# Experts 2 to 7: rows turned by a DRAM round trip and VectorE instead of TensorE

**Profile.** One profiled execution on the slowest core, in us unless ns is written; L12 is line 12 of the kernel. 1 busy time (PEld: TensorE's weight loads), 2 busy tenths in 40 slices (PEclk: granted clock), 3 DMA queues, 4 the chain that ended last, 5 costly groups with the idle time before them and its releaser, 6 DMA issues.

```text
span 1252.2 us, 31121 instructions
## 1 busy us (share of the span) xinstructions
PE 1221.8 (98%) x11916; PEld 981.1 (78%) x11916; DVE 974.7 (78%) x1957; ACT 633.2 (51%) x1814; POOL 404.7 (32%) x477
## 2 busy tenths in 40 slices
PE   8999999999999999999999999999999999999998
PEld 8988677777777778787877878878788876788786
DVE  5649778888887678998998989899887885755563
ACT  4447433433333565554555565564655643755652
POOL 3213354545433102122222222321312231654362
PEclk9999999999999999999999999999999999999999
DMA  8542144443432435656566575684756014654620
GB/s 261 185 142 68 52 149 158 161 147 129 129 103 78 160 96 137 182 126 159 171 163 188 131 196 155 152 213 116 189 139 200 28 60 167 237 171 158 201 79 24
DMA packets 213681, 180.37 MB, mean 144 GB/s; under 512 B 128089, under 2 KB 164977, under 8 KB 213538
## 3 DMA queue, kind: packets, MB, share of 16 engines
q1 hardware_dynamic: 205218, 154.81, 42.9%
q0 software_dynamic: 8320, 23.62, 5.3%
HBM read 111.50 MB, written 70.39 MB: 145 GB/s over the span
## 4 chain that ended last, share of the span: by engine, by line
PE 77%; DVE 10%; ACT 5%; DMA 4%; issue 2%; SPq 1%; POOL 0%; DVEq 0%; POOLq 0%; ACTq 0%
PE bank L71 19%; PE bank L73 17%; PE bank L72 17%; PE bank L2455 5%; PE bank L2483 4%; PE bank L2439 2%; PE bank L2470 2%; PE bank L1306 2%; PE bank L1276 2%; ACT b_prob L1704 1%; DMA b_pt<-main_probs 1%; DMA main_probs<-b_prob 1%; DMA raw<-in_L_xattn_Wkv_dram 1%; DVE b_prob L1941 1%; PE bank L1250 1%
## 5 line engine op out<-in xcount | busy, mean ns | idle before, releaser
L1704 ACT ACTIVATE b_prob<-bank,b_neg_top 128x155 f32<-128x155 f32 x496 | 187.7, 418 | 101.4 <-DVE b_neg_top L1930 101.4
L71 PE MATMUL bank<-turned_h,big_h 128*128 128x512 f32 x320 | 130.0, 406 | 1.2 <-DVE turned_l L2199 1.2
L73 PE MATMUL bank<-turned_h,big_l 128*128 128x512 f32 x320 | 125.3, 392 | 0.0
L72 PE MATMUL bank<-turned_l,big_h 128*128 128x512 f32 x320 | 124.8, 390 | 0.0
L71 PE MATMUL bank<-b_wo_h,b_ot_h 128*128 128x512 f32 x256 | 108.9, 425 | 5.0 <-DVE b_ot_l L1968 3.3
L1704 ACT ACTIVATION_READ_ACCUMULATOR b_prob<-bank,b_neg_top 128x1 f32 x496 | 109.4, 221 | 0.0
L1941 DVE TENSOR_TENSOR b_prob<-b_prob,b_recip 128x930 f32<-128x930 f32 (+1 forms) x93 | 102.8, 1105 | 3.2
L1930 DVE TENSOR_REDUCE b_neg_top<-bank 128x6 f32<-128x930 f32 (+1 forms) x93 | 91.8, 1011 | 17.0 <-PE bank L2455 17.0
L73 PE MATMUL bank<-b_wo_h,b_ot_l 128*128 128x512 f32 x256 | 101.6, 397 | 0.0
L72 PE MATMUL bank<-b_wo_l,b_ot_h 128*128 128x512 f32 x256 | 100.9, 394 | 0.0
L1639 POOL TENSOR_TENSOR b_y_rstd<-b_var,minus_half 128x1 f32<-128x1 f32 x32 | 21.5, 671 | 201.0 <-DVE b_var L1920 200.8
(11 more groups left out here) (362 smaller groups left out, 3295.2 us busy)
## 6 DMA issues: line engine op xcount, KB each, us to landing
b_pt<-main_probs SPq DMA_DIRECT2D x108, 160.0 KB
wide<-in_L_ffn_W_dram SPq DMA_DIRECT2D x16, 1024.0 KB, 5.4
main_probs<-b_prob SPq DMA_DIRECT2D x54, 256.0 KB, 2.5
b_pt<-main_probs SPq DMA_DIRECT2D x108, 96.0 KB, 2.4
main_probs<-b_prob SPq DMA_DIRECT2D x27, 384.0 KB, 3.0
slot_rows<-empty_row SPq DMA_DIRECT2D x8, 1032.0 KB, 5.5
a_xr<-in_x_dram SPq DMA_DIRECT2D x32, 256.0 KB, 2.9
x_scratch<-a_xr SPq DMA_DIRECT2D x32, 256.0 KB, 2.5
```

Of the source, the lines that this page charges most:

```text
L71: pe.matmul(out, lh, rh, start=first, stop=False)
L72: pe.matmul(out, lh, rl, start=False, stop=False)
L73: return pe.matmul(out, ll, rh, start=False, stop=last)
L1704: last = act.activation(prob[:, n % 2, j, h:h + 2 * L2 - 1:2], burst_banks(n, b)[:, h, o:o + L2], ACT.Exp, bias=neg_top[:, n % 2, h, j:j + 1],
```

**Starting point.**

| what | value |
|---|---|
| time, median of 3 runs | 1252.86 us |
| the profiled execution's own time | 1253.87 us |
| its span | 1252.2 us |
| TensorE (PE) matmul busy | 1221.8 us, 98% |
| VectorE (DVE) busy | 974.7 us, 78% |
| ScalarE (ACT) busy | 633.2 us, 51% |
| GpSimd (POOL) busy | 404.7 us, 32% |
| mean granted TensorE clock | 0.997 |
| share of PE in the chain that ended last | 77% |

**Reference program.**

```python
expert_in = einsum('nd,nec->ecd', x, dispatch)          # 512 gated rows for each of 8 experts
h   = relu(einsum('ecd,edf->ecf', expert_in, W1) + b1)  # 512 x 512 weights
eo  = einsum('ecf,efd->ecd', h, W2) + b2
out = einsum('ecd,nec->nd', eo, combine)                # gated, back to the token's place
return x + out
```

**Modification.** For experts 2 to 7, TensorE's transposes are left out. VectorE norms the rows of e + 2 at the end of the work on e, one expert earlier in program order. The sync engine (SP) stores the 1 MB of normed rows to DRAM, waits for the store, and loads them back in four transfers, one for each group of 32 partitions. Each transfer moves pieces of 128 elements (512 bytes), so that a group of partitions holds its 128 features of all rows. VectorE then transposes 32 x 32 blocks in place, and the high and low parts are made from SBUF and not from PSUM. The rows of w1 are loaded in four transfers in the matching order of features. The load of w2 moves behind the store and the four loads, and the biases are loaded ahead of the store.

```diff
+    y_dram = nc.dram_tensor("normed_rows", (G, P, D), F32, kind="Internal").ap()
+    def carried(e):
+        return not isinstance(e, int) or e > 1
+    def blocks(k):
+        return y[:, k, :].rearrange("p (a c t) -> p c a t", a=4, c=KD)
+    def across(a, k):
+        return a[:, :, k * P:(k + 1) * P].rearrange("p c (a t) -> p c a t", a=4)
...
-                for m, w in enumerate((w1, w2)):
-                    need(sp, s["w_low"], 2 * (e - 2) + m + 1)
-                    sp.dma_start(raw[:, m, :].rearrange("p (k n) -> p k n", k=KD),
-                                 w[bass.ds(e, 1), :, :].rearrange("a (k p) n -> p (a k) n", p=P))\
-                        .then_inc(s[f"w_loaded{m}"], 16)
+                need(sp, s["w_low"], 2 * (e - 2) + 1)
+                for b in range(4):
+                    sp.dma_start(raw[32 * b:32 * b + 32, 0, :].rearrange("p (k n) -> p k n", k=KD),
+                                 w1[bass.ds(e, 1), P * b:P * (b + 1), :].rearrange("a (k p) n -> p (a k) n", k=KD))\
+                        .then_inc(s["w_loaded0"], 16)
...
+            if carried(e) and not opens(e):
+                carry(e)
+        def carry(e):
+            sp.wait_ge(s["normed"], G * e)
+            sp.dma_start(y_dram.rearrange("k p d -> p k d"), y[:, :, :]).then_inc(s["y_stored"], 16)
+            sp.wait_ge(s["y_stored"], 16 * (e - 1))
+            for b in range(4):
+                sp.dma_start(y[32 * b:32 * b + 32, :, :].rearrange("j k (a i) -> j (k a) i", a=4),
+                             y_dram.rearrange("k (a j) (b i) -> b j (k a) i", a=4, b=4)[b]).then_inc(s["y_moved"], 16)
...
+                if carried(e + 1):
+                    need(sp, s["w_low"], 2 * (e - 1) + 2)
+                    sp.dma_start(raw[:, 1, :].rearrange("p (k n) -> p k n", k=KD),
+                                 w2[bass.ds(e + 1, 1), :, :].rearrange("a (k p) n -> p (a k) n", p=P))\
+                        .then_inc(s["w_loaded1"], 16)
...
         def xt_copy(e, k):
-            need(act, s["x_turned"], G * (e - 1) + k + 1)
+            if carried(e):
+                act.wait_ge(s["h_done"], KD * e)
+                act.wait_ge(s["y_blocked"], G * (e - 2) + k + 1)
+                act.activation(across(xt_h, k), blocks(k), ACT.Copy).then_inc(s["x_high"], 1)
+                return
...
+        def turn_blocks(e, first, end):
+            if first == 0:
+                dve.wait_ge(s["y_moved"], 64 * (e - 1))
+            for k in range(first, end):
+                dve.transpose(y[:, k, :], y[:, k, :]).then_inc(s["y_blocked"], 1)
...
         def work(e, par, more):
             h_low(e, 0)
             h_low(e, 1)
-            if more:
+            if more and not carried(e + 1):
                 norm(e + 1, 1 - par)
...
             h_low(e, 3)
             if more and not opens(e):
-                weights(e + 1, 1 - par, 0)
+                turn_blocks(e + 1, 0, 1)
             for k in range(G):
                 finish(e, par, k)
+                if more and carried(e + 1):
+                    if k == 0:
+                        turn_blocks(e + 1, 1, G)
+                    if k == 1:
+                        weights(e + 1, 1 - par, 0)
+                        for n in range(G):
+                            xt_copy(e + 1, n)
+                    continue
...
+            if not isinstance(e, int) or e + 2 < E:
+                norm(e + 2, par)
             if more:
                 tail(e + 1, 1 - par)
                 weights(e + 1, 1 - par, 1)
...
-                if more:
+                if more and not carried(e + 1):
                     for n in ((0, 1), (2,), (3,), ())[k]:
                         turn(e + 1, n)
```

More of the change, by code:

```diff
@@ L2787, in experts @@
              "normed scaled based tails x_turned x_high x_low h_done h_relu h_high h_low "
-             "o_done res_made scattered0 scattered1 scattered2 scattered3").split()
+             "o_done res_made scattered0 scattered1 scattered2 scattered3 y_stored y_moved y_blocked").split()
     s = {n: sem("c_" + n) for n in names}
@@ L2888, in weights @@
         def weights(e, par, m):
-            need(act, s[f"w_loaded{m}"], 16 * e)
+            need(act, s[f"w_loaded{m}"], 64 * e - 48 if m == 0 else 16 * e)
             act.activation(w_h[par][:, m, :, :], raw[:, m, :].rearrange("p (k n) -> p k n", k=KD), ACT.Copy)\
@@ L2906, in xt_copy @@
         def xt_copy(e, k):
-            need(act, s["x_turned"], G * (e - 1) + k + 1)
+            if carried(e):
[3 more added lines that the diff above has]
+                return
+            need(act, s["x_turned"], k + 1)
             act.activation(xt_h[:, :, k * P:(k + 1) * P],
@@ L2945, in norm @@
         def norm(e, par):
-            need(dve, s["x_turned"], G * (e - 1))
+            if carried(e):
+                dve.wait_ge(s["x_low"], G * (e - 1))
             rows_there(dve, e, par)
@@ L2963, in tail @@
                 .then_inc(s["tails"], 1)
+        def turn_blocks(e, first, end):
[3 more added lines that the diff above has]
+                dve.transpose(y[:, k, :], y[:, k, :]).then_inc(s["y_blocked"], 1)
         def xt_copy(e, k):
             need(dve, s["x_high"], G * (e - 1) + k + 1)
+            if carried(e):
+                dve.tensor_tensor(across(xt_l, k), blocks(k), across(xt_h, k).bitcast(F32), ALU.subtract)\
+                    .then_inc(s["x_low"], 1)
+                return
             dve.tensor_tensor(xt_l[:, :, k * P:(k + 1) * P],
```

**After the run.** New time over old: 1.0072, so slower.

The changed kernel took 1263.84 us (median of 10 runs, 1260.44 to 1266.55) beside 1253.55 us before (median of 10, 1251.99 to 1259.34). The ratio is 1.0072, with a 95% interval of 1.0057 to 1.0086: about 9.0 us slower (7.1 to 10.8). The profiled execution has a span of 1264.8 us.

The account below looks back on a forecast made before the run. The prediction took TensorE to bound the experts before, and after the change a loop of 13 us of VectorE plus 11.5 us of transfers, about 24.5 us per expert. Adding 2 to 3 us over six experts, it predicted 1255 us, range 1244 to 1275.

Parts of the forecast that it names:

- TensorE bounds the experts: In one expert's 24.20 us before the change, TensorE is busy for 24.14 us and VectorE works 14.63 us.
- its transposes: 16 TensorE transposes leave each of six expert periods, about 2.3 us each time: at most 14 us, more likely 9 us saved.
- a loop through VectorE and two transfers: Per expert, VectorE's work, then the store, then the four loads: about 24.5 us, against TensorE's 22 to 22.7 without transposes.
- VectorE's part of the loop: Four transposes, four output rows, one weights' split, four low parts and the next expert's four norms: 13 us in program order.
- the transfers' term: Store and loads of 1 MB each, 5.4 us apiece, 10.8 us in a row, plus 0.7 us for wake-ups and queue company: 11.5 us.
- the slower side: Over six experts 2 to 3 us more; chance 0.64 of within 1%, 0.32 of slower by over 1%.
- The sum: VectorE's 13 us plus 11.5 us of transfers: a period of some 24.5 to 24.7 us instead of 24.2.
- The forecast's rival: 512-byte pieces and contention with w1 and scattered rows: transfers 15 us, periods 28 us, about 1276 us; slower by over 1%: 0.32.

**Why the prediction came out as it did.**

The main cause: the change is slower because the rows' round trip through DRAM, store and loads in a row, closes a loop with VectorE that is longer than TensorE's work on an expert. With the trip left out and all else kept, the kernel took 1249.38 us, 6.9 us faster than the kernel before by the ratio of runs on the same chip; with it, 1263.84 us, 9.0 us slower. One period of the changed kernel, from one expert's first block transpose to the next one's, is 11.8 us of VectorE, 6.1 us of store and 7.4 us of loads, 25.3 us, where TensorE had kept a period of 24.2 us before.

Point by point:

- That TensorE bounds the experts, and that its transposes were worth at most 14 and more likely 9 us, was near: without the trip the experts' stage, from expert 0's last output row to expert 7's, is 6.7 us shorter. It isn't 9, since with the trip left out the period is 23.2 us and not 22.7: TensorE then waits some 0.4 us for the low parts of the rows.
- That the change closes a loop through VectorE and two transfers, and that the loop and not VectorE's load is the new bound, was right: VectorE is busy for 16.8 us in a period of 25.3.
- VectorE's part of the loop was put at 13 us and is 11.8. The forecast added mean times of single instructions; in the trace the next one starts before the record of the last one ends (four low parts at 0.69 take 2.49 us, not 2.75). The 0.69 us of a transpose came from a row that mixes 384 and 640 columns; with the 512 columns here it is 0.686.
- The step that failed is the transfers' term: 11.5 us by the forecast, 13.5 us measured in a typical period and up to 15.3. A load of 1 MB of weights, 5.4 us, was taken as the price of both.
    - The store took 6.0 to 6.4 us in four of the six trips. During these the store's queue moved 1.36 to 1.40 MB, of which 1.05 MB are the store's; the rest is what was left of w1 and the biases, issued ahead of it, and output rows move in another queue. In the first 1.5 us of one of them, from 1166.2 us on, only 70 to 250 GB/s move, and then 340 to 440; 736 of the 1405 packets of its 6 us have under 512 bytes, though the store's own pieces are 2 KB. The first and the last store, with 1.07 and 1.30 MB moved, took 4.9 and 4.5 us. The change itself splits the load of w1 into four loads of 32 partitions, and in the 2 us before this store its queue moved 218 GB/s on average, where the kernel before loaded w1 near 390. Which of these transfers holds the store up no run separates.
    - The loads took 7.4 us. Two changes of the loads show what of that is their form; both leave out the exchange of blocks between the groups of partitions, so they only price the transfer. Over 128 partitions each, in the same 512-byte pieces, the loads took 6.6 us, and in 2 KB pieces over 128 partitions 5.9 us. So the 32-partition destination is the larger part (0.9 us of a load, 1.0 us of a period), the pieces the smaller (0.5 to 0.7 us of a load).
- That the forecast came out on the slower side was in part luck, as its two errors offset each other: VectorE's measured 11.8 us with the forecast's own 11.5 us for the transfers make 23.3 us, less than the 24.2 us before, and that sum would have said faster.
- The sum was 6 us short: 24.5 to 24.7 us forecast per expert and 2 to 3 us in all, against 25.3 us and 9.0 us; the time itself stayed inside the forecast's 1244 to 1275 us. The first trip cost 3.5 us by itself, which the forecast didn't see: the norms for expert 2 took 4.06 us and the loads behind them 8.5 us. Norms of other experts took 1.9 to 2.2 us. Of all the norms these alone run beside GpSimd's additions into `c_base` (lines below the list); with the trip left out they do so too and take 3.88 us. No run moved the additions, so that they slow the norms is not shown.
- The forecast's rival, pieces and contention that make the transfers 15 us, named parts of what happened but not their weight. For the loads the pieces count for 0.5 to 0.7 us, and contention was not it: holding w2 and the next rows back until the blocks had landed left the loads at 7.5 us and made the kernel slower still, 1269.75 us. For the store contention fits the traces and is not shown by a run. The destination wasn't in the forecast.

GpSimd's additions and the norms for expert 2 in the changed kernel (start us, length us):

```profile
1082.63 5.43 POOL L2896 TENSOR_TENSOR c_base<-c_base,rows 128x512 f32<-128x512 f32 x4 [4.81 <-ACT c_base L2933]
1084.73 4.06 DVE L2985 TENSOR_SCALAR tiles<-rows 128x512 f32<-128x512 f32 x4
```

The better price stood in the trace of the kernel before: cross-attention moves its probabilities the same way, in four loads of 32 partitions each. The throughput of the kernel before, 40 slices of 0.4 us from 700 us; four loads of blocks are issued from 706.17 us on, in the 16th slice, and move from the 18th on:

```profile
GB/s 133 207 194 155 156 7 0 0 0 200 328 356 335 361 59 0 0 12 170 256 271 192 165 189 173 175 210 236 295 353 351 231 0 0 41 0 0 0 0 0
```

From 165 to 210 GB/s in the 22nd to the 27th slice, behind a first peak of 271, with 256-byte pieces: the level that the 512-byte and the 2 KB pieces showed later. The Trainium skill, "SBUF — State Buffer", section "Door 1: The DMA port swizzle (why `[64,N]` ≈ `[32,N]`)", says that partitions 0 to 31 reach 8 of the 16 ports that DMA has into SBUF, and gives 189 GB/s for 32 partitions against 328 for 128 at 1 MiB. This case's trace agrees on the lower level, 170 to 220 GB/s, and shows some 390 at the upper one.

What stays open: the medians differ by 10.3 us and the ratio says 9.0, of which the experts' stage of the one profiled execution shows 7.6; the rest is not placed. The code ahead of the experts didn't change, and in the profiles of eight kernels expert 0's last output row starts anywhere within 9.7 us. The share of a transfer's time that is latency was not measured by itself.

**What to carry to other kernels.**

Work moved off the bounding engine is only a gain if the way round fits into that engine's time: add the detour's latencies in the order in which they wait for one another, and compare the loop with the period, before counting busy time. Price a transfer by a row with the same destination and pieces, not by one with the same bytes; here the kernel's loads into 32 partitions ran at half the rate of its weights. And where an engine's wait shows on one buffer, moving that buffer's work may only move the wait: the loop has to get shorter.

**What the runs showed of the hardware.**

Four loads of 32 partitions each, one behind the other, ran at 165 to 220 GB/s for most of their time with 256-byte, 512-byte and 2 KB pieces; with 512-byte pieces that held alone in the queue, too. Loads over 128 partitions ran for most of theirs at 270 to 350 GB/s with 512-byte pieces and at some 390 with 2 KB pieces, as in the weights of the kernel before.

TensorE's clock fell to half in two of the five periods of the change, behind idle stretches of 2.5 and 2.6 us. After the second of them, matmuls of 512 columns start 0.43 us apart (the first 0.59) for 3.3 us and 0.23 us apart again after that. TensorE's time line of the kernel after:

```profile
1153.00 0.39 PE L73 MATMUL bank<-c_w_h,c_ht_l 128*128 128x512 f32 x1
1156.01 0.80 PE L71 MATMUL bank<-c_w_h,c_ht_h 128*128 128x512 f32 x1 [2.61 <-DVE wide L3032]
1156.60 0.63 PE L72 MATMUL bank<-c_w_l,c_ht_h 128*128 128x512 f32 x1
1157.03 0.63 PE L73 MATMUL bank<-c_w_h,c_ht_l 128*128 128x512 f32 x1
...
1159.47 0.40 PE L73 MATMUL bank<-c_w_h,c_ht_l 128*128 128x512 f32 x1
```

and the granted clock in the windows around it (third number from the end): 1.2 GHz for 0.50, 2.4 GHz for 1.00:

```profile
1150.00:1153.00 3.00, 3.00 (x14) 2.41 (x13) 0.00 (x0) 1.30 (x3) 3.00 (x3) 1.00 1.15 201
...
1156.00:1159.30 3.30, 3.29 (x8) 2.62 (x9) 3.30 (x5) 2.68 (x5) 1.06 (x2) 0.50 0.80 300
1159.30:1162.00 2.70, 2.70 (x13) 2.19 (x12) 2.70 (x4) 0.99 (x1) 2.15 (x1) 1.00 0.09 24
```

It cost next to nothing here: from the first block transpose to the store's issue that period took 11.56 us, and the whole period 25.1 us, no longer than its neighbours of 27.1 and 25.3. In this kernel a loop through VectorE and two transfers is the bound, and TensorE had slack even for 3 us at half its clock.
